# TensorE's program of a looped decoder layer written out for all steps

## What was changed

TensorE's program no longer uses `run`: a Python loop writes out all steps from -1 to 72, each with a plain number for its tile. Whether a step counts as looped, and so which waits it leaves out, is no longer taken from the number's kind but given by a flag, true for steps 12 to 61 as before, so the order of the work and the waits of each step are what they were; a wait that compared with a register now compares with a constant. The other engines keep their loops.

```diff
--- before.py
+++ after.py
@@ -185,11 +185,10 @@
         class Tile:
 
 
-            def __init__(self, base, off):
-                self.base, self.off = base, off
-                self.looped = not isinstance(base, int)
+            def __init__(self, base, off, looped=False):
+                self.base, self.off, self.looped = base, off, looped
                 self.n = base + off
-                self.par = (off if self.looped else base + off) % 2
+                self.par = (base + off if isinstance(base, int) else off) % 2
 
                 self.landed = (self.n - self.par) * 8 + 16
 
@@ -200,18 +199,18 @@
         class Step:
 
 
-            def __init__(self, base, off=0):
-                self.base, self.off = base, off
+            def __init__(self, base, off=0, looped=False):
+                self.base, self.off, self.looped = base, off, looped
 
             def tile(self, stage):
-                return Tile(self.base, self.off + 1 - stage)
+                return Tile(self.base, self.off + 1 - stage, self.looped)
 
         def run(eng, body, first=-1):
             for s in range(first, LOOP_FROM):
                 body(Step(s))
             with eng.Fori(LOOP_FROM, LOOP_TO - 1, 2) as s:
-                body(Step(s, 0))
-                body(Step(s, 1))
+                body(Step(s, 0, True))
+                body(Step(s, 1, True))
             for s in range(LOOP_TO, LAST_STEP + 1):
                 body(Step(s))
 
@@ -236,7 +235,7 @@
 
             for back in range(1, (LAST_STAGE + 1) * len(held)):
                 stage, done = held[(me - back) % len(held)]
-                tile = Tile(s.base, s.off + 1 - stage - (len(held) - 1 - me + back) // len(held))
+                tile = s.tile(stage + (len(held) - 1 - me + back) // len(held))
                 if tile.exists():
                     return done, tile.n + 1
             return (rope_ready, 1) if held is in_bank0 else (ident_loaded, 16)
@@ -520,7 +519,8 @@
                     pe.wait_ge(a_cq, t3.n + 1)
                     cross_scores().then_inc(t_cs, 1)
 
-            run(pe, step)
+            for s in range(-1, LAST_STEP + 1):
+                step(Step(s, 0, LOOP_FROM <= s < LOOP_TO))
 
         @block.scalar
         def _(act):
```

## What the kernel has to compute

```python
def attn(x, W_qkv, W_out):
    q, k, v = split(x @ W_qkv)                      # 16 heads of 64
    q, k = rotary(q), rotary(k)
    w = softmax(mask(q @ k.T * 0.125))              # causal, 64 x 64 for each head
    return (w @ v) @ W_out

def xattn(q, c, ...):
    qh, kh, vh = q @ Wq.T + bq, c @ Wk.T + bk, c @ Wv.T + bv   # 16 heads of 8
    return softmax(qh @ kh.T * 8 ** -0.5) @ vh @ Wo.T + bo

def ffn(x, weights, scale, bias):
    w = (weights >= 0) * 2 - 1
    return clip((x @ w.T) * scale + bias, -100, 100)

x = x + attn(layernorm(x), ...)
x = x + xattn(layernorm(x), ctx, ...)
x = x + ffn(layernorm(x), ...)
```

## Baseline

| | |
|---|---|
| time, median of 3 executions | 982.85 us (980.38 to 983.25) |
| profiled execution, its time | 978.04 us |
| its span, first to last instruction | 976.2 us |
| mean granted TensorE clock | 0.986 |
| PE busy (matmul) | 935.2 us, 96% |
| PEld busy (weight load) | 846.6 us, 87% |
| DVE / ACT / POOL busy | 879.3 (90%) / 714.8 (73%) / 805.9 us (83%) |
| chain that ended last, by engine | PE 91%, issue 2%, DVE 2%, SPq 2% |
| instruction queues q8 / q14 | 0.62 MB / 0.11 MB |

### One profiled run, no edit

How to read it: one execution, slowest core, us unless ns; L and a number is a source line. 1 busy time by engine, 2 the same in 40 slices (tenths; PEclk the granted TensorE clock), 3 DMA queues, 4 the chain that set the end, 5 groups by cost and what they waited for, 6 DMA issues and landing times.

```text
span 976.2 us, 45922 instructions
## 1 busy us (share of the span) xinstructions
PE 935.2 (96%) x18882; PEld 846.6 (87%) x18882; DVE 879.3 (90%) x1478; ACT 714.8 (73%) x1540; POOL 805.9 (83%) x967
## 2 busy tenths in 40 slices
PE   4799999999999999999999999999999999999975
PEld 3689989889989999998998999999899999989863
DVE  3799999899999999999999999999999999999862
ACT  2367777777777787787777778778777877877773
POOL 2567888888888988988898898888889889888765
PEclk8899999999999999999999999999999999999997
DMA  5444343344343343334334334433433433443300
GB/s 165 99 94 95 80 111 80 87 95 93 84 107 83 80 106 91 85 92 106 80 83 107 85 82 102 97 84 88 107 81 81 107 88 84 97 102 80 83 17 15
DMA packets 64404, 87.46 MB, mean 90 GB/s; under 512 B 13536, under 2 KB 47456, under 8 KB 64352
## 3 DMA queue, kind: packets, MB, share of 16 engines
q1 hardware_dynamic: 64352, 86.73, 37.5%
HBM read 15.37 MB, written 4.19 MB: 20 GB/s over the span
## 4 chain that ended last, share of the span: by engine, by line
PE 91%; issue 2%; DVE 2%; SPq 2%; POOL 1%; ACT 1%; DMA 1%; POOLq 0%; DVEq 0%; ACTq 0%
PE slot L341 22%; PE bank L382 12%; PE slot L406 11%; PE slot L390 7%; PE slot L375 6%; PE slot L366 6%; PE slot L399 5%; PE slot L347 3%; PE slot L348 3%; PE slot L349 3%; PE bank L481 2%; PE slot L356 2%; PE bank L415 2%; PE bank L439 1%; PE bank L470 1%
## 5 line engine op out<-in xcount | busy, mean ns | idle before, releaser
L341 PE MATMUL slot<-xnT,w_qk 128*128 128x128 f32 x2048 | 244.4, 279 | 5.8 <-ACT v L589 5.6
L341 PEld LDWEIGHTS slot<-xnT,w_qk 128*128 128x128 f32 x2048 | 238.8, 195 | 7.1 <-ACT v L589 6.8
L821 POOL TENSOR_TENSOR cprobs<-cexps,cinv 128x1024 f32<-128x1024 f32 x64 | 121.8, 1903 | 72.3 <-DVE cinv L654 70.0
L779 POOL TENSOR_TENSOR qT<-q_cos,q_swap 128x1024 f32<-128x1024 f32 x64 | 152.3, 2379 | 10.0 <-DMA q_swap<-q_sin 9.0
L796 POOL TENSOR_TENSOR kT<-k_cos,k_swap 128x1024 f32<-128x1024 f32 x64 | 151.8, 2371 | 0.8 <-DMA k_swap<-k_sin 0.8
L785 POOL TENSOR_TENSOR probs<-exps,pinv 128x1024 f32<-128x1024 f32 x64 | 122.1, 1908 | 10.6 <-DVE pinv L694 10.5
L382 PE MATMUL bank<-wo,oT 128*128 128x128 f32 x1024 | 124.8, 275 | 0.0
L382 PEld LDWEIGHTS bank<-wo,oT 128*128 128x128 f32 x1024 | 119.4, 192 | 0.0
L769 POOL TENSOR_TENSOR rstd<-veps,neg_half 128x1 f32<-128x1 f32 x192 | 105.5, 550 | 15.0
L599 ACT ACTIVATE ck_j<-bank,cbk_j,jmask 128x128 f32<-128x128 f32 x256 | 97.0, 467 | 0.0
L634 DVE TENSOR_TENSOR q_sin<-slot,rope_s 128x1024 f32<-128x1024 f32 x64 | 78.4, 1225 | 14.1 <-PE slot L341 12.8
(11 more groups left out here) (92 smaller groups left out, 2304.4 us busy)
## 6 DMA issues: line engine op xcount, KB each, us to landing
q_swap<-q_sin SPq DMA_DIRECT2D x256, 128.0 KB, 2.4
k_swap<-k_sin SPq DMA_DIRECT2D x256, 128.0 KB, 2.3
x_in<-in_x SPq DMA_DIRECT2D x64, 64.0 KB, 1.8
x_res<-in_x SPq DMA_DIRECT2D x64, 64.0 KB, 1.9
ctxT<-in_ctx_t SPq DMA_DIRECT2D x64, 64.0 KB, 1.9
out_y<-y SPq DMA_DIRECT2D x64, 64.0 KB, 1.8
w_qk<-in_w_q SPq DMA_DIRECT2D x1, 512.0 KB, 3.8
w_qk<-in_w_k SPq DMA_DIRECT2D x1, 512.0 KB, 3.9
```

The costliest lines, as they stand in the source:

```text
L341: last = mm(cols, w[:, pair * P:(pair + 1) * P], xT[:], start=True, stop=True)
L779: tt(qT[:], q_cos[:], q_swap[:], ALU.add).then_inc(g_q, 1)
L821: tt(cprobs[:], cexps[:], for_heads(cinv, SEQ), ALU.mult).then_inc(g_cprobs, 1)
```

## Timing with the edit

Slower: a run takes 1.9% more time than it did.

With TensorE's program written out the kernel takes 999.89 us (median of 4 executions, 997.65 to 1001.3) beside 981.62 us for the kernel before (977.95 to 983.25): a ratio of 1.0189, 95% interval 1.0153 to 1.0226, or 18.3 us more. The profiled execution has a span of 997.9 us, 21.7 us over the one of before.

The account below looks back on a forecast made before the run. TensorE was taken to bound the kernel, without slack: 0 us for removing the loop plus 15 us for late code (from 12 to 25) gave 983 + 15 = 998 us, range 985 to 1012 us.

Parts of the forecast that it names:

- The loop itself costs nothing, so 0 us for taking it away: TensorE's loop turn: no idle time there in the chain, so removing the branch and register arithmetic is worth 0 us.
- All code has to be brought in, an estimated 2.5 MB instead of 0.62: TensorE's code on queue q8: every instruction executed once and brought from memory, some 2.5 MB after against 0.62 MB before.
- 26 steps' worth of code becoming 74: TensorE's program: about 26 steps' worth of code becomes 74 when written out, given beside the estimate of some 2.5 MB.
- late code in the burst of small matmuls: Attention's short 64x64 matmuls in straight-line code: TensorE idle for "issue", 1.16 us at 186.42 and 1.31 us at 918.61.
- 0.24 to 0.50 us for each of 50 steps, 12 to 25 us, taken as 15: The 50 formerly looped steps: each pays 0.24 to 0.50 us for late code, 12 to 25 us in all, 15 taken.
- A loss in proportion to the number of steps: The 50 formerly looped steps: loss reckoned as a fixed cost per step, 50 x 0.24 to 50 x 0.50 us.
- The rival, that the holes come from all engines fetching at once and vanish when only TensorE does: Straight-line stretches: stalls are engines' competition; TensorE alone is served in time, kernel stays at 983 us; within 0.3% given 0.15.

## Looking back

### Why the prediction was right, and where its terms were off

The kernel forecast at 998 us (985 to 1012), slower, took 999.89 us, 18.3 us or 1.9% more than before. Its steps one by one:

**The loop itself costs nothing, so 0 us for taking it away: right.** After the first pass looped steps took 14.32 to 14.33 us each, with no wait of TensorE between 205 and 900 us; the good steps of the written-out program take 14.31 to 14.33 us.

**All code has to be brought in, an estimated 2.5 MB instead of 0.62: right.** The instruction queue q8 moved 2.44 MB in 149 pieces of 16 KB. A share of 1% of the DMA engines' time is no bandwidth problem. The count given with it, 26 steps' worth of code becoming 74, was wrong: it would make 0.62 MB into 1.8. The first and last steps are partial, and in instructions (596 in a full step) some 16 full steps' worth became 64; the estimate holds by the 18,882 matmuls and as many weight loads, at 256 instructions in 16 KB.

**The main cause: late code in the burst of small matmuls.** Forecast from two holes of 1.16 and 1.31 us that the kernel before had in its straight-line code, and shown. In the 50 written-out steps TensorE's instructions came late by 13.2 us of the 19.6 us lost, 15 times, and each time where a new piece of 256 instructions (16 KB) begins, in or right behind the dense end of a step. Such a piece was ready 2.8 to 4.4 us after TensorE had begun the one before it; the 64x64 matmuls use 138 instructions per us, so a piece that lies in the burst is used up in some 2 us. Two programs with the same written-out steps, padded to 640 instructions by semaphore increments, and the same 2.59 MB of code, but with pieces that begin 51 instructions apart in the step, took 1037.0 and 1006.3 us; late instructions at pieces' beginnings made 28.9 and 4.6 us in their 50 steps. In the slower one such an instruction came in every second step.

**0.24 to 0.50 us for each of 50 steps, 12 to 25 us, taken as 15: the term held, the choice in it was low.** The 50 steps lost 19.6 us in the profile, 0.39 each. I had put the idle holes at 0.24, from six straight steps of the kernel before that were 3.0 us longer than looped ones, and thought that the rest of these 3.0 us might be start-up disorder of other queues. It is no start-up matter: two late first instructions of a piece (0.82 and 1.43 us, 0.37 a step) and one wait for ctxT, the context tile of the cross-attention, (0.69 us) make 2.9 of the 3.0 us. While a piece of code is under way, an issue of a DMA by SyncE can take up to 2.1 us instead of 0.6 (all 76 issues over 0.9 us in the written-out kernel overlap such a piece), and ctxT then comes late to TensorE, eight times in these steps, 5.0 us. Nor is this a term to be added: with four ctxT buffers instead of two, filled a step earlier, those waits were gone and the kernel took 999.1 us all the same, as the late first instructions grew from 13.2 to 16.4 us in the 50 steps. A TensorE that is held up elsewhere gives the next piece time to arrive; that reason for the missing gain is argued, not shown.

**A loss in proportion to the number of steps: right in size for the full kernel, wrong as a rule.** With only 24 of the 50 steps written out I expected 24/50 of the loss, 988 to 994 us, and the kernel took 998.7: these steps lost 13.8 us, while the full program lost 7.3 us in them (some 4 us more were lost outside the 50 steps, unexplained). What counts is where the pieces begin in a step. With 596 instructions a step and 256 a piece that place wanders slowly, four instructions in three steps, so the full program passed through bad and good places; the short one met bad ones. That the full program's total came near the middle of the range is in part luck of that kind: with the same code volume per step the place alone moved the padded kernels by 3%.

**The rival, that the holes come from all engines fetching at once and vanish when only TensorE does: wrong.** The other engines looped all the while, q14 moved its 0.11 MB as before, and the late instructions went on to the end.

**A rival of the experiments, that the loop's form matters and not its code: wrong.** A loop of ten steps with register waits took 1024.4 us. Its 383 KB are not kept, so 2.56 MB came in, and each of four returns cost 3.5 to 4.0 us of standing and then slower matmuls; without the eight steps at and behind the returns the other 42 still lost 19 us. The loop of two steps, 77 KB, is kept: 0.62 MB is the code outside it and one copy of it. The Trainium skill, "Runtime: NRT & Kernel Launch", section "Instruction fetch mechanics", gives TensorE's instruction memory as 128 KiB; 77 KB kept and 383 KB not agree with it. The same section of the Trainium skill says that a taken branch outside a window of two pages forces a fetch and that kernels therefore prefer full unrolling. Here the two-step body is almost five pages of 16 KB long, its branch cost nothing, and full unrolling cost 1.9%; the measurement decides.

### What to carry to other kernels

Where an engine is busy all the time and part of its program is dense with short instructions, keep the loop body small enough to be kept (77 KB were on TensorE, 383 KB were not, and no run lies between) and look at the instruction queues in the profile: if they move a fresh copy for each step, count the instructions of the densest stretch against 256 and the time it takes against the 2.8 to 4.4 us that the next piece needed here. Idle time "issue" in the midst of a row of equal matmuls is the mark of it; whether it falls on the first instruction of a piece can be counted, each instruction of a loop taken once. A change that only shifts instructions can then move the time by per cents, so a small gain or loss of a written-out program is no verdict on the change that was tried in it.

### What the runs showed of the hardware that I had not expected

- A return to the beginning of a loop body of 383 KB cost 3.5 to 4.0 us of standing, while the return of a 77 KB body cost nothing. At the first of the four TensorE stood for 3.9 us; the granted clock, 1.00 before it, was 0.64 on the mean of the four microseconds after it, 1.2 GHz for part of them and 2.4 GHz for the rest, and the step behind it took 1.7 us more. The holes of 1.2 us in the written-out kernel did not lower it: 1.00 in the window behind one, from 235 to 238 us.
- The end of a code piece's transfer is not the moment at which it can run: in the written-out kernel the first instruction of a piece never started less than 1.17 us behind the end of its record.
- While a code piece is under way the issue of a data DMA can take longer: one by SyncE took 1.73 us at 379.14 us instead of 0.59, though the code queue q8 has a share of only 1% of the DMA engines' time. Not each one does: 152 issues overlap a record of q8, 76 of them took over 0.9 us.
- 44 semaphore increments a step, one to three between 128x128 products of 0.22 us (two matmuls each), cost 4.5 us in 50 steps of the loop by the medians and 8.5 us by the traces, 0.09 to 0.17 us a step; in written-out code the best steps carried some 0.17 us more on top of it, for a reason left open.
